# A recommendation tower on one core: picks and fill first in a step, layer 1 last, no picks ahead for the next step, top layers for two groups at a time

### Which function is being tuned?

```python
e = jnp.stack([tbl_0[ids[:, 0]], ..., tbl_38[ids[:, 38]]], axis=1)   # 1024 x 39 x 16
Xi = X0 = e
for W in [W0, W1]:                          # 39*39 x 128, 39*128 x 128
    z = jnp.einsum('bmd,bnd->bdmn', X0, Xi)
    z = z.reshape(z.shape[0], z.shape[1], M0 * mi)
    Xi = jnp.einsum('bdp,po->bod', z, W)
    res.append(Xi)
z = jnp.sum(jnp.concatenate(res, axis=1), axis=-1)          # 1024 x 256
h = jnp.concatenate([z, dense_ctx], axis=1)
h = jnp.maximum(h @ W_top1 + b_top1, 0.0)                   # 512
h = jnp.maximum(h @ W_top2 + b_top2, 0.0)                   # 256
return h @ W_top3                                           # 1024 x 1
```

### What does the change do?

The work itself stays but for the top layers; its order in a step is another. In a step, TensorE starts with the pick of `first` and three picks, has the layer 2 or top-layer pieces ("fill") between the picks, multiplies the layers of the step before, and does layer 1 of the chunks and the turn of x last. Nothing is picked or prepared for the next step before the chunks of this one are made: VectorE prepares step s + 1 after the last product of step s. The ring of products grows from 5 to 7 and the buffers of the high parts from 3 to 4, and chunk 4 is split in place of chunk 5. Groups 0 to 5 go through the top layers in pairs, with 256 columns a matmul, in steps 12, 20 and 28 (before: one group each in steps 8, 12, ..., 28); both layers' results are copied into `outs`. Layer 2 gets its 13 matmuls a step as 5, 6 and 2.

```diff
-SPLIT = (0, 1, 3, 5)
+SPLIT = (0, 1, 3, 4)
 SMALL_ROWS = (32, 64, 96)
 SMALL_FIELDS = [(32 + i) % NF for i in range(SMALL)]
 
 AHEAD = 3
-RING = 5
+RING = 7
 EMBS = 3
 
 WT1_AT = 0
@@ -54,8 +54,10 @@
 
 MLP1, MLP2 = H1 // P, H2 // P
 MLP = MLP1 + MLP2 + 1
-
-L2_PART = {0: (0, 5), 3: (5, 9), 5: (9, 13)}
+L2_FIELDS = (5, 6, 2)
+L2_STEP = sum(L2_FIELDS)
+
+TOPS = [((0, 1), 12), ((2, 3), 20), ((4, 5), 28), ((6,), None), ((7,), None)]
...
             def pick_first(s):
                 pe.wait_ge(turned, s + 1)
-                if s >= 2:
-                    pe.wait_ge(x1t_ready, s - 1)
                 nc.tensor.matmul(work_ps[:, :], select[:, 0, :], x3[:, s % 2, :],
                                  start=True, stop=True).then_inc(first_picked, 1)
 
-            def pick(n):
+            def pick(s, c):
+                n = CHUNKS * s + c
                 if n >= AHEAD:
                     pe.wait_ge(made, n - AHEAD + 1)
-                nc.tensor.matmul(z_ps[n % AHEAD][:, :], select[:, 1 + n % CHUNKS, :], x3[:, n // CHUNKS % 2, :],
+                nc.tensor.matmul(z_ps[n % AHEAD][:, :], select[:, 1 + c, :], x3[:, s % 2, :],
...
             def turn_x(s):
                 pe.wait_ge(first_ready, s + 1)
                 if s:
-                    pe.wait_ge(xb_ready, s)
-                if s >= 2:
-                    pe.wait_ge(prod_ready, 2 * (s - 1))
+                    pe.wait_ge(prod_ready, 2 * s)
                 for g in range(BLOCKS):
                     last = nc.tensor.transpose(x_ps[:, g * NM:(g + 1) * NM], first[0:NM, s % 2, g * P:(g + 1) * P],
                                                eye[0:NM, 0:NM])
                 last.then_inc(x_turned, 1)
 
             def multiply_layers(s, half):
-                pe.wait_ge(x1t_ready, s + 1)
-                pe.wait_ge(xb_ready, min(s + 2, STEPS))
-                if s or half:
-                    pe.wait_ge(prod_ready, 2 * s + half)
+                if half == 0:
+                    pe.wait_ge(x1t_ready, s + 1)
+                    pe.wait_ge(xb_ready, s + 1)
+                else:
+                    pe.wait_ge(prod_ready, 2 * s + 1)
...
-                    nc.tensor.matmul(top_bank(g, i), weights[0:ND, WTD_AT + i * P:WTD_AT + (i + 1) * P],
-                                     dense_sb[0:ND, g * GB:(g + 1) * GB], start=True, stop=False)
-                    nc.tensor.matmul(top_bank(g, i), weights[:, WT1_AT + i * P:WT1_AT + (i + 1) * P],
-                                     prod[:, g % 2, NF, :], start=False, stop=False)
-                    last = nc.tensor.matmul(top_bank(g, i), weights[:, WT1_AT + H1 + i * P:WT1_AT + H1 + (i + 1) * P],
-                                            out2[:, :], start=False, stop=True)
+                    nc.tensor.matmul(bank_ps, weights[0:ND, WTD_AT + i * P:WTD_AT + (i + 1) * P],
+                                     dense_sb[0:ND, batch], start=True, stop=False)
+                    for layer in range(2):
+                        at = WT1_AT + layer * H1 + i * P
+                        last = nc.tensor.matmul(bank_ps, weights[:, at:at + P], outs[:, layer, cols],
+                                                start=False, stop=layer == 1)
...
+            def fill(s, i):
+
+                if layer2_in(s) is not None and i < len(L2_FIELDS):
+                    at = L2_STEP * (s % GROUP - 1) + sum(L2_FIELDS[:i])
+                    layer2(layer2_in(s), at, at + L2_FIELDS[i])
+                if top_layers_in(s) is not None:
+                    top_layers(top_layers_in(s), i)
...
-            pick_first(0)
-            for s, c, n in slots():
-                if s >= 0:
-                    if layer2_in(s) is not None and c in L2_PART:
-                        at = 13 * (s % GROUP - 1)
-                        layer2(layer2_in(s), at + L2_PART[c][0], at + L2_PART[c][1])
-                    if c == 3 and s + 1 < STEPS:
-                        pick_first(s + 1)
-                if n + AHEAD < STEPS * CHUNKS:
-                    pick(n + AHEAD)
-                if s < 0:
-                    continue
-                if n == 0:
+            for s in range(STEPS):
+                pick_first(s)
+                for c in range(AHEAD):
+                    pick(s, c)
+                if s == 0:
                     pe.wait_ge(ws_ready, 4)
-                if top_layers_in(s) is not None:
-                    top_layers(top_layers_in(s), c)
-                if c == 1:
-                    turn_x(s)
-                layer1(s, c, n)
-                if c == 0 and s:
+                fill(s, 0)
+                if s:
                     turn_x1(s - 1)
-                if c == 2 and s:
+                pick(s, 3)
+                fill(s, 1)
+                pick(s, 4)
+                fill(s, 2)
+                if s:
                     multiply_layers(s - 1, 0)
-                if c == 5 and s:
+                layer1(s, 0)
+                pick(s, 5)
+                fill(s, 3)
+                if s:
                     multiply_layers(s - 1, 1)
+                layer1(s, 1)
+                pick(s, 6)
+                fill(s, 4)
+                layer1(s, 2)
+                fill(s, 5)
+                layer1(s, 3)
+                turn_x(s)
+                layer1(s, 4)
+                fill(s, 6)
+                layer1(s, 5)
+                layer1(s, 6)
...
-            def copy_out2(g):
+            def copy_outs(g):
+                at = slice(g % 2 * GB, (g % 2 + 1) * GB)
+                if g in (2, 4, 6):
+                    act.wait_ge(mlp_done, MLP * (g // 2 - 1) + MLP1)
+                nc.scalar.copy(outs[:, 0, at], prod[:, g % 2, NF, :])
                 act.wait_ge(l2_done, g + 1)
-                if g:
-                    act.wait_ge(mlp_done, MLP * (g - 1) + MLP1)
-                nc.scalar.copy(out2[:, :], l2_ps[:, 0:GB]).then_inc(out2_ready, 1)
-
-            def end_top(g, i):
-                act.wait_ge(mlp_done, MLP * g + i + 1)
+                nc.scalar.copy(outs[:, 1, at], l2_ps[:, 0:GB]).then_inc(outs_ready, 1)
...
+            def end_fill(s, i):
+                if top_layers_in(s) is not None:
+                    end_top(top_layers_in(s), i)
+                if i == len(L2_FIELDS) - 1 and layer2_in(s) is not None and s % GROUP == GROUP - 1:
+                    copy_outs(layer2_in(s))
 
             act.wait_ge(ws_ready, 1)
             nc.scalar.copy(ws_h[:, :, :], ws_a[:, :, :]).then_inc(ws_ready, 1)
             part_high(0)
             part_mid(0)
-            copy_first(0)
-            for s, c, n in slots():
-                if s >= 0:
-                    if c == 0 and s:
-                        if top_layers_in(s - 1) is not None:
-                            end_top(top_layers_in(s - 1), CHUNKS - 1)
-                        copy_x1(s - 1)
-                    if c and top_layers_in(s) is not None:
-                        end_top(top_layers_in(s), c - 1)
-                    if c == 1 and s:
-                        copy_x1t(s - 1)
-                    if c == 1 and s + 1 < STEPS:
-                        part_high(s + 1)
-                    if c == 2 and s + 1 < STEPS:
-                        part_mid(s + 1)
-                    if c == 3:
-                        if s:
-                            copy_prod(s - 1, 0)
-                        if s + 1 < STEPS:
-                            copy_first(s + 1)
-                    if c == 6:
-                        if s:
-                            copy_prod(s - 1, 1)
-                        if s % GROUP == GROUP - 1 and s > GROUP:
-                            copy_out2(s // GROUP - 1)
-                if n + AHEAD < STEPS * CHUNKS:
-                    round_high((n + AHEAD) // CHUNKS, (n + AHEAD) % CHUNKS, n + AHEAD)
+            for s in range(STEPS):
+                copy_first(s)
+                round_high(s, 0)
+                end_fill(s, 0)
+                if s:
+                    copy_x1t(s - 1)
+                round_high(s, 1)
+                end_fill(s, 1)
+                round_high(s, 2)
+                end_fill(s, 2)
+                if s:
+                    copy_prod(s - 1, 0)
+                round_high(s, 3)
+                end_fill(s, 3)
+                if s:
+                    copy_prod(s - 1, 1)
+                round_high(s, 4)
+                end_fill(s, 4)
+                round_high(s, 5)
+                end_fill(s, 5)
+                round_high(s, 6)
+                if s + 1 < STEPS:
+                    part_high(s + 1)
+                    part_mid(s + 1)
+                end_fill(s, 6)
+                copy_x1(s)
...
-            part_rest(0)
-            part_low(0)
-            turn_parts(0)
-            for s, c, n in slots():
-                if n + AHEAD < STEPS * CHUNKS:
-                    multiply_fields((n + AHEAD) // CHUNKS, (n + AHEAD) % CHUNKS, n + AHEAD)
-                if c == 1 and 0 <= s < STEPS - 1:
-                    part_rest(s + 1)
```

(152 more changed lines are left out.)

13 lines of the change are left out of this document (7 added, 6 removed).

### What did one profiled run look like?

The page is one execution under the profiler, slowest core; times in us unless marked ns, Lnnn a source line. Parts: engine busy times, 40 slices in busy tenths (PEclk is TensorE's granted clock), DMA queues, the critical chain, the costliest instruction groups (busy, mean ns, idle before and its releaser), DMA issues.

```text
span 503.1 us, 7259 instructions
## 1 busy us (share of the span) xinstructions
PE 443.7 (88%) x2526; PEld 298.7 (59%) x2568; DVE 319.1 (63%) x522; ACT 234.2 (47%) x450; POOL 322.0 (64%) x324
## 2 busy tenths in 40 slices
PE   5455978899999999999999999999998999999997
PEld 1122544566666666666666666666666666666696
DVE  3355677677776777577766777577766777577400
ACT  1223544444465445444454545454455455545322
POOL 6777777777777777777777777777776776000000
PEclk9769788899999999999999999999999999999999
DMA  4047000000000000000000000000000000000000
GB/s 137 6 104 205 8 7 6 8 7 7 7 7 8 6 7 7 8 8 6 7 6 8 7 7 6 8 8 8 6 8 6 8 6 7 2 0 1 0 1 1
DMA packets 13860, 8.43 MB, mean 17 GB/s; under 512 B 6520, under 2 KB 11904, under 8 KB 13824
## 3 DMA queue, kind: packets, MB, share of 16 engines
q0 software_dynamic: 10240, 2.58, 5.8%
q1 hardware_dynamic: 3584, 5.39, 3.7%
HBM read 7.94 MB, written 0.00 MB: 16 GB/s over the span
## 4 chain that ended last, share of the span: by engine, by line
PE 81%; issue 8%; POOL 6%; DVE 3%; DMA 2%; ACT 1%; another core or an unknown queue 0%; DVEq 0%; ACTq 0%; POOLq 0%
PE l_ps L350 15%; PE x_ps L303 11%; PE prod_ps L335 9%; PE z_ps L285 9%; PE x_ps L298 8%; POOL emb L268 6%; PE x_ps L299 6%; PE x_ps L300 6%; PE work_ps L311 3%; PE l_ps L373 2%; PE l_ps L364 2%; PE l_ps L366 2%; PE prod_ps L322 2%; PE x_ps L294 2%; DMA emb<-in_tables,rows_at 1%
## 5 line engine op out<-in xcount | busy, mean ns | idle before, releaser
L268 POOL DMA_INDIRECT emb<-in_tables,rows_at x320 | 321.8, 1006 | 102.9 <-issue 95.1
L579 DVE TENSOR_TENSOR products<-z_ps,first 128x512 f32<-128x512 f32 x224 | 154.1, 688 | 126.0 <-PE z_ps L285 98.7
L465 ACT CAST high<-products 128x512 fp32r<-128x512 f32 x128 | 79.1, 618 | 163.3 <-DVE products L579 162.4
L350 PEld LDWEIGHTS l_ps<-prod,w_sb 128*128 128x128 f32 x624 | 77.6, 191 | 26.2 <-issue 26.2
L593 DVE TENSOR_TENSOR low<-products,high 128x512 fp32r<-128x512 f32 x128 | 87.2, 681 | 0.1
L350 PE MATMUL l_ps<-prod,w_sb 128*128 128x128 f32 x624 | 83.0, 279 | 0.6
L335 PE MATMUL prod_ps<-xb,x1t 64*128 64x160 f32 x512 | 52.7, 324 | 28.3 <-issue 24.2
L285 PE MATMUL z_ps<-x,select 128*128 128x512 bf16 x191 | 76.7, 404 | 0.9 <-issue 0.3
L298 PE MATMUL x_ps<-high,ws_h 128*128 128x512 f32 x128 | 71.1, 556 | 4.7 <-ACT x L471 3.9
L303 PE MATMUL x_ps<-products,ws_a 128*128 128x512 f32 x128 | 69.7, 628 | 0.2 <-issue 0.2
L335 PEld LDWEIGHTS prod_ps<-xb,x1t 64*128 64x128 f32 x512 | 37.9, 188 | 51.1 <-issue 50.9
(11 more groups left out here) (59 smaller groups left out, 384.7 us busy)
## 6 DMA issues: line engine op xcount, KB each, us to landing
emb<-in_tables,rows_at POOLq DMA_INDIRECT x320, 2.4
weights<-in_wt SPq DMA_DIRECT2D x2, 512.0 KB
select_f<-in_select SPq DMA_DIRECT2D x1, 512.0 KB, 3.3
ws_a<-in_w0a SPq DMA_DIRECT2D x1, 448.0 KB, 3.9
ws_b<-in_w0b SPq DMA_DIRECT2D x1, 448.0 KB, 5.6
idx<-in_ids SPq DMA_DIRECT2D x1, 140.0 KB, 5.5
out_y<-y SPq DMA_DIRECT2D x8, 0.5 KB
eye<-in_eye SPq DMA_DIRECT2D x1, 64.0 KB, 3.0
```

The costliest lines, as they stand in the source:

```text
L268: pool.indirect_dma_start(emb[0:rows, s % EMBS, j, :], None, tables, bass.IndirectOffsetOnAxis(ap=rows_at[0:rows, s, j:j + 1].bitcast(U32) ...
L350: last = nc.tensor.matmul(l2_ps[:, 0:GB], w1_sb[:, m, :], prod[:, g % 2, m, :], start=m == 0, stop=m == NF - 1)
L465: nc.scalar.copy(high[:, i % 3, :], products[:, n % RING, :]).then_inc(split_high, 1)
L579: nc.vector.tensor_tensor(products[:, n % RING, :].rearrange("p (b d) -> p b d", d=D), z_ps[n % AHEAD][:, :].rearrange("p (d b) -> p b d", ...
```

### How long did it take before?

| | before |
|---|---|
| time, median of 3 runs | 499.96 us (499.76 to 500.77) |
| profiled execution, its own time | 504.92 us |
| its span | 503.1 us |
| TensorE matmuls (PE) busy | 443.7 us, 88% |
| TensorE weight loads (PEld) busy | 298.7 us, 59% |
| VectorE (DVE) busy | 319.1 us, 63% |
| ScalarE (ACT) busy | 234.2 us, 47% |
| GpSimd (POOL) busy | 322.0 us, 64% |
| chain that ended last, shares | PE 81%, issue 8%, POOL 6%, DVE 3%, DMA 2%, ACT 1% |

### Faster or slower?

The kernel now needs 4.4% less time.

The changed kernel takes 478.59 us (median of 4 runs, 476.81 to 479.16), against 500.32 us (499.76 to 500.77) for the kernel before beside it: a ratio of 0.956, 95% interval 0.9532 to 0.9588.

The account below looks back on a forecast made before the run. The prediction took the order of the step, not a full engine, as the bound: 14 us gained at the start, 4 lost in steps 5 to 31, the end unchanged, net 10 less: 490 us, range 480 to 500.

Parts of the forecast that it names:

- The start, forecast as 14 us: Early steps: steps 2 to 4 follow directly from 49.7 us at 12.4 us; step 5 begins at 87 us, not 101.
- 21 x 13.2 + 3 x 21.5 + 3 x 12.4 = 379 us, a loss of 4: Steps 5 to 31: layer-2, paired top-layer and bare steps sum to 379 us, against 375 us before.
- The layer-2 step: Steps with layer 2: about 12.2 us of TensorE work, ScalarE's copies between its roundings; estimated 13.2 us, near 13.3 before.
- The idle 1.03 us: TensorE's idle time in a layer-2 step before the change, ahead of its multiplication of the layers: 1.03 us.
- The bare step: Steps without layer 2 or top layers: VectorE sets them in the new order, at about 12.4 us.
- VectorE's row: In a bare step: seven products at 0.688 us and five low parts of about the same, then the preparation.
- The preparation with the pick and the first copy: End of a bare step: preparing the next step in a row with ScalarE, first pick and copy, some 4 us.
- The way to slower that was feared: Preparation row open in every step: 0.6 us more in 27 later steps, 16 us, giving 506 us; slower had 0.14.
- The pairs of groups: Top-layer steps: 21.5 us for a pair against 15.9 for a single group, but three of six become bare steps.

### Why the prediction had the right sign and half the size

**The main cause.** TensorE works its instructions in program order, and before, it had two things to wait for in the middle of a step: the spread x of the running step (a matter of the shared bank), at which it lost 1.05 us in a layer-2 step (the spread ended at 274.23 us, the multiplication behind it began at 274.33), and behind it the turned rows of the next step, a wait that the first one hid. These steps took 13.3 us for 12.3 us of TensorE's own work. The change puts the turn of x and the preparation where nothing stands behind them to be held up, and these steps take 12.5 us; with them the steps from 5 to 31 took 363.0 us for 376.0. The proof is the kernel before with only the turn of x made late and the preparation moved one chunk earlier: it keeps its own order of picks and layer 1 and takes 481.3 us, against 502.0 for the kernel before beside it, with 360.0 us for steps 5 to 31; the changed kernel takes 478.6. The two gain about the same in sum, but not in the same places: by the copy of x1 in step 4 the changed kernel was 15.0 us ahead of before, this one 8.2. One of the two moves alone, the late turn of x, gave layer-2 steps of 13.5 us and a total of 499.3: the wait of 1.05 us turned into one of 1.10 at the pick. The Trainium skill says the same of the engine's order ("PSUM — Partial Sum Buffer", Engine vs sequencer instructions): matmuls start and complete in program order. The traces agree: in step 0 of the kernel before the low part of chunk 3 was done at 32.5 us, and the matmuls that use it came only behind the pick for step 1, which stood idle for 6.08 us until 34.8.

**The start, forecast as 14 us, came out as 15.0 us between the profiles, but to less in the timed runs.** The prediction let step 2 begin as soon as its rows arrive and set step 5 at 87 us for 101. The copy of x1 that ends step 4 came at 85.4 us for 100.4. The reason holds: a step no longer waits for the next one's rows. With the preparation put back inside the step, the first copy of x1 went from 32.1 to 38.8 us and that of step 4 from 85.4 to 91.2; that is 6.65 of the 9.6 us by which the first copy comes earlier than before (41.7), and the remaining 3 were not isolated. That the sum came so close is in part luck: step 2 took 13.6 us at a granted clock of 0.75, the next two 11.1 and 11.3, where 12.4 was forecast for each.

The 15.0 us hold for a long run of the kernel before. The medians differ by 21.7 us; 13.0 of them lie in steps 5 to 31 and none at the end, so that by this estimate some 9 us are left for the start, if the later steps take as long in the timed runs as in the profiles. The runs point to the start as the place of the spread: in 13 runs of the kernel before the mean granted clock was 0.973 to 0.976 in those of 499.4 to 500.6 us and 0.963 to 0.969 in those of 501.9 to 505.8 us, and in the profiled execution it was below 1.00 only in the first 100 us. There it was 0.88 in the bare steps of 13.76 us, and 1.00 after in the one of 11.11; the late turn of x alone brought them to 11.40 us with a clock of 1.00. How much of the 2.4 us was the wait and how much the lower level of the clock stays open.

**The step that failed: "21 x 13.2 + 3 x 21.5 + 3 x 12.4 = 379 us, a loss of 4".** Steps 5 to 31 took 363.0 us for 376.0, a gain of 13.0. The 21 layer-2 steps measured 263.6 us, not 277.2; the three bare ones 33.3, not 37.2; the three with pairs 66.1, not 64.5. The main term that failed is that of the layer-2 step, 13.2 us, which is 13.6 of the 16 us between forecast and measured:

- The layer-2 step was put at 13.2 us, "near the 13.3 of before". The idle 1.03 us had been read and were not taken off: TensorE's work of 12.2 us, which the prediction itself gives, was the number to go by. The prediction also didn't name the second wait, for the turned rows, which had to go with the first: with the first one gone alone these steps took 13.5 us. The steps came to 12.5 us, and to 12.29 with the preparation inside the step.

The bare step is the smaller part, 3.9 us. Its mechanism was right (VectorE's row of products, low parts and preparation closes it) and its size was wrong:

- VectorE's row was summed by durations. In a chain without waits its instructions start closer than their 0.69 us: the five from 234.13 to 236.65 us of the changed kernel are 0.61, 0.60, 0.60 and 0.71 apart. Twelve of them took 7.7 us, where 12 x 0.688 gives 8.3. Timeline of DVE after:

```profile
234.13 0.69 DVE L621 TENSOR_TENSOR low<-products,high 128x512 fp32r<-128x512 f32 x1
234.74 0.69 DVE L606 TENSOR_TENSOR products<-z_ps,first 128x512 f32<-128x512 f32 x1
235.34 0.68 DVE L621 TENSOR_TENSOR low<-products,high 128x512 fp32r<-128x512 f32 x1
235.94 0.69 DVE L606 TENSOR_TENSOR products<-z_ps,first 128x512 f32<-128x512 f32 x1
236.65 0.69 DVE L616 TENSOR_TENSOR small<-products,small 32x512 fp32r<-32x512 f32 x1
```

- The preparation with the pick and the first copy was put at some 4 us. In the same bare step it took 3.6 us, from the end of the last product at 240.47 us to the next step's first product at 244.10. The two together put the first products of the two steps 11.35 us apart (the copies of x1 11.11), where 12.4 was forecast.

The gain of the layer-2 steps, 18.8 us, is not all at the one wait: 9.0 us of it lie in the six steps just behind a top step before (14.0 us each), 10.8 in fourteen others (13.3 to 12.5). Part of the 9.0 is only where the border between two steps lies: in the changed kernel with single groups again, a top step was 1.7 us longer than before and the step behind it 1.8 us shorter.

**The way to slower that was feared** (the row of preparation open in every step, 0.6 us more in each) exists, but is small. TensorE still has layer 1 of the last chunks to do while VectorE prepares, and the changed kernel with the preparation inside the step shows the price: 12.53 against 12.29 us, 0.24 us a layer-2 step. With it inside, steps 5 to 31 took 3.9 us less, and the start up to the copy of step 4 took 5.8 us more; timed, the two kernels take 478.6 and 478.4 us.

**The pairs of groups** do not explain the gain. The prediction let the three steps of a pair and the three bare ones between them cost 6 us more than the six steps of one group before, and they cost 5.8. With single groups again, all else as changed, the kernel takes 478.7 us for 478.6.

**The size of the whole.** The prediction took 10 us off the timed 500, from rows of an execution that took 504.9. The two profiles differ by 28.1 us (15.0 at the start, 13.0 in steps 5 to 31), the medians by 21.7. So the steps from 5 on were 17 us better than forecast (13.0 gained, not 4 lost), and the start, by the estimate above, some 5 us worse than its 14, which hid a part of that error.

### What carries over to other kernels?

In an engine that works in program order, write down for each wait what ready work stands behind it, and place what must be waited for where the least does; then take the engine's own work of a step as the floor, and expect the step to come near it. Removing one wait shows only what it is worth while the others stand: here the first one removed gave nothing in the later steps, because a second stood 3 us behind it, and both together took 16 us off steps 5 to 31. Where steps are fed by gathers, look at the first steps by themselves: work that is finished before the next rows arrive is a gain that every later step keeps.

### What did the runs show that I had not expected?

- VectorE's instructions in a chain of 128x512 operations start 0.60 us apart while each shows 0.69 us, so that sums of durations overstate a full row by about a tenth.
- The kernel before spread over 499.39 to 505.81 us in 13 runs, while the changed kernel kept within 476.81 to 479.16 in four. Its granted clock was 0.88 in the early steps of the profiled run, in which TensorE stood still between chunks, and 1.00 in those of the changed kernel from 63 us on, at the same instructions; which of the two follows from the other no run here shows.
- Making the layer-2 steps still shorter (12.21 us) made the kernel slower (484.6 against 481.3 us): the gathers of GpSimd, which no wait of the kernel before named between 120 and 430 us, are then waited for (ScalarE 11.3 us in 7 places). That they explain the loss is inferred.
